# A recommendation tower on one core: splits and first turns in other slots, and the last sum in two split passes

## The edit

The first turns of period 0 come one slot later. The splits of hot tables 4 and 5 go from (0, 13) and (1, 2) to (1, 1) and (1, 3). The weights are loaded in slots 0 to 5 of period 2, added in slot 5 and split in slots 6 to 12 of that period instead of period 3. The sum with W3 took, for each half chunk, the scaled activations as TensorE's weights and a column of ones as the moving data; now the activations are split into high and low parts by an item `split`, and two passes of 256 columns are made with the column of ones as weights. The result is a row, which is stored for each chunk; before, columns were collected for seven chunks, turned at the end and stored together. Items of the perceptron move by one or two slots.

```diff
-MLP_ODD = {6: (1, "h1", 0), 9: (1, "h1", 1), 0: (2, "h2", 0), 1: (2, "h2", 1), 3: (2, "y", 0)}
+MLP_ODD = {6: (1, "h1", 0), 9: (1, "h1", 1), 0: (2, "h2", 0), 1: (2, "h2", 1), 3: (2, "split", 0), 5: (2, "y", 0)}
-MLP_LAST = {0: (2, "h2", 0), 1: (2, "h2", 1), 3: (2, "y", 0), 5: (1, "h1", 0), 7: (1, "h1", 1), 9: (1, "h1", 2)}
+MLP_LAST = {0: (2, "h2", 0), 1: (2, "h2", 1), 3: (2, "split", 0), 5: (2, "y", 0), 6: (1, "h1", 0), 8: (1, "h1", 1),
+            10: (1, "h1", 2)}
-HI_AT = {..., (0, 11): 3, (0, 13): 4, (1, 2): 5, (1, 5): 6, (1, 8): 7, (1, 11): 8, (2, 2): 9}
-LO_AT = {..., (0, 12): 3, (1, 0): 4, (1, 3): 5, (1, 6): 6, (1, 9): 7, (1, 12): 8, (2, 3): 9}
-W_LOAD_AT = {(2, 5): 0, (2, 6): 1, (2, 7): 2, (2, 8): 3, (2, 9): 4, (2, 10): 5}
-W_ADD_AT = (2, 12)
-W_HI_AT = {(3, s): s for s in range(W_ITEMS)}
-W_LO_AT = {(3, s + 1): s for s in range(W_ITEMS)}
+HI_AT = {..., (0, 11): 3, (1, 1): 4, (1, 3): 5, (1, 5): 6, (1, 8): 7, (1, 11): 8, (2, 2): 9}
+LO_AT = {..., (0, 12): 3, (1, 2): 4, (1, 4): 5, (1, 6): 6, (1, 9): 7, (1, 12): 8, (2, 3): 9}
+W_LOAD_AT = {(2, s): s for s in range(W_ITEMS)}
+W_ADD_AT = (2, 5)
+W_HI_AT = {(2, 6 + s): s for s in range(W_ITEMS)}
+W_LO_AT = {(2, 7 + s): s for s in range(W_ITEMS)}
+Y_STORE_AT = 8
 def xt_at(T):
-        out.setdefault((b + 1) * slots(T) // n - 1, []).append(b)
+        s = (b + 1) * slots(T) // n - 1
+        out.setdefault(min(s + 1, slots(T) - 1) if T == 0 else s, []).append(b)
 # SP
+            def store_y(u):
+                sp.wait_ge(y_ready, u + 1)
+                sp.dma_start(out[u * CHUNK:(u + 1) * CHUNK, :].rearrange("(a s) o -> a (s o)", a=1), y_row[:, :]
+                             ).then_inc(stored, 16)
+                    if t == 1 and s == Y_STORE_AT and c >= 2:
+                        store_y(c - 2)
 # PE
-                    pe.wait_ge(hw_ready, u + 1)
-                    for h in range(TILES):
-                        last = nc.tensor.matmul(bank[:, h:h + 1], h2[:, 0, h * P:(h + 1) * P], ones[:, :],
-                                                start=True, stop=True)
+                    pe.wait_ge(hw_lo_ready, u + 1)
+                    nc.tensor.matmul(bank[0:1, 0:CHUNK], ones_r[:, :], h1_hi[:, 0, :], start=True, stop=False)
+                    nc.tensor.matmul(bank[0:1, 0:CHUNK], ones_r[:, :], h1_lo[:, 0, :], start=False, stop=True
+                                     ).then_inc(y_done, 1)
             mlp_item(LC - 1, "y", 0)
-            pe.wait_ge(y_ready, LC)
-            nc.tensor.transpose(ps_g[0:NTILE - TILES, 0:P], y_all[:, :], ident[:, :]).then_inc(y_turned, 1)
 # ACT, item "split"
+                    act.wait_ge(hw_ready, u + 1)
+                    nc.scalar.copy(h1_hi[:, 0, :], h2[:, 0, :]).then_inc(hw_hi_ready, 1)
 # DVE, items "split" and "y"
+                    dve.wait_ge(hw_hi_ready, u + 1)
+                    nc.vector.tensor_tensor(h1_lo[:, 0, :], h2[:, 0, :], h1_hi[:, 0, :], ALU.subtract
+                                            ).then_inc(hw_lo_ready, 1)
-                    nc.vector.tensor_copy(y_all[:, TILES * u:TILES * (u + 1)], bank[:, 0:TILES]).then_inc(y_ready, 1)
+                    if u > 0:
+                        dve.wait_ge(stored, 16 * u)
+                    nc.vector.tensor_copy(y_row[:, :], bank[0:1, 0:CHUNK]).then_inc(y_ready, 1)
 # DVE, after the last period
+            mlp_item(CHUNKS - 2, "split", 0)
+            last_z()
             mlp_item(CHUNKS - 2, "y", 0)
-            last_z()
-            dve.wait_ge(y_turned, 1)
-            nc.vector.tensor_copy(y_sb, ps_g[0:NTILE - TILES, 0:P]).then_inc(y_sb_ready, 1)
```

More of the change, by code:

```diff
@@ L112 @@
 LOAD_AT = {(0, 2): 5, (0, 4): 6, (1, 1): 7, (1, 4): 8, (1, 7): 9}
-HI_AT = {(0, 5): 0, (0, 7): 1, (0, 9): 2, (0, 11): 3, (0, 13): 4, (1, 2): 5, (1, 5): 6, (1, 8): 7, (1, 11): 8, (2, 2): 9}
-LO_AT = {(0, 6): 0, (0, 8): 1, (0, 10): 2, (0, 12): 3, (1, 0): 4, (1, 3): 5, (1, 6): 6, (1, 9): 7, (1, 12): 8, (2, 3): 9}
-W_LOAD_AT = {(2, 5): 0, (2, 6): 1, (2, 7): 2, (2, 8): 3, (2, 9): 4, (2, 10): 5}
-W_ADD_AT = (2, 12)
-W_HI_AT = {(3, s): s for s in range(W_ITEMS)}
-W_LO_AT = {(3, s + 1): s for s in range(W_ITEMS)}
+HI_AT = {(0, 5): 0, (0, 7): 1, (0, 9): 2, (0, 11): 3, (1, 1): 4, (1, 3): 5, (1, 5): 6, (1, 8): 7, (1, 11): 8, (2, 2): 9}
+LO_AT = {(0, 6): 0, (0, 8): 1, (0, 10): 2, (0, 12): 3, (1, 2): 4, (1, 4): 5, (1, 6): 6, (1, 9): 7, (1, 12): 8, (2, 3): 9}
+W_LOAD_AT = {(2, s): s for s in range(W_ITEMS)}
+W_ADD_AT = (2, 5)
+W_HI_AT = {(2, 6 + s): s for s in range(W_ITEMS)}
+W_LO_AT = {(2, 7 + s): s for s in range(W_ITEMS)}
 HEAD_DENSE_SLOT = 5
+Y_STORE_AT = 8
 def w1_row(n, m):
@@ L164, in dlrm_kernel @@
         ones = sb("ones", [P, 1])
+        ones_r = sb("ones_r", [P, 1], F32R)
         row_no_i = sb("row_no_i", [P, 18], I32)
@@ L196, in dlrm_kernel @@
         h2 = sb("h2", [P, M2, CHUNK])
-        y_all = sb("y_all", [P, NTILE - TILES])
         y_row = sb("y_row", [1, CHUNK])
         h2_stage = h2[:, :, :].rearrange("p k s -> p (k s)")
-        y_sb = dense_x[0:NTILE - TILES, 0:P]
         z_dram = nc.dram_tensor("z_dram", (2, J, NQ * NV, NQ), F32, kind="Internal").ap()
@@ L233, in dlrm_kernel @@
         ones_ready = sem("ones_ready")
+        ones_r_ready = sem("ones_r_ready")
         z_ones = sem("z_ones")
@@ L264, in dlrm_kernel @@
         hw_ready = sem("hw_ready")
+        hw_hi_ready = sem("hw_hi_ready")
+        hw_lo_ready = sem("hw_lo_ready")
         y_done = sem("y_done")
@@ L276, in dlrm_kernel @@
         y_row_ready = sem("y_row_ready")
-        y_turned = sem("y_turned")
-        y_sb_ready = sem("y_sb_ready")
         stored = sem("stored")
@@ L384, in _ @@
                 load_z(sp, NTILE - 1, k)
-            first, last = out[0:P * (NTILE - TILES), :], out[P * (NTILE - TILES):BATCH, :]
-            sp.wait_ge(y_sb_ready, 1)
-            sp.dma_start(first.rearrange("(k p) o -> k (p o)", p=P), y_sb).then_inc(stored, 16)
+            store_y(CHUNKS - 2)
             sp.wait_ge(y_row_ready, 1)
-            sp.dma_start(last.rearrange("(a s) o -> a (s o)", a=1), y_row[:, :]).then_inc(stored, 16)
-            sp.wait_ge(stored, 32)
+            sp.dma_start(out[BATCH - CHUNK:BATCH, :].rearrange("(a s) o -> a (s o)", a=1), y_row[:, :]
+                         ).then_inc(stored, 16)
+            sp.wait_ge(stored, 16 * CHUNKS)
         @block.gpsimd
@@ L471, in mlp_item @@
             def mlp_item(u, what, i):
+                if what == "split":
+                    return
                 bank = mlp_bank(u, what, i)
@@ L477, in mlp_item @@
                         pe.wait_ge(w_ready, W_ITEMS)
-                        pe.wait_ge(ones_ready, 1)
+                        pe.wait_ge(ones_r_ready, 1)
                     if i == 0:
@@ L500, in mlp_item @@
                     last.then_inc(h2_done, 1)
-                else:
-                    pe.wait_ge(hw_ready, u + 1)
-                    for h in range(TILES):
-                        last = nc.tensor.matmul(bank[:, h:h + 1], h2[:, 0, h * P:(h + 1) * P], ones[:, :],
-                                                start=True, stop=True)
-                    last.then_inc(y_done, 1)
+                elif what == "y":
+                    pe.wait_ge(hw_lo_ready, u + 1)
+                    nc.tensor.matmul(bank[0:1, 0:CHUNK], ones_r[:, :], h1_hi[:, 0, :], start=True, stop=False)
+                    nc.tensor.matmul(bank[0:1, 0:CHUNK], ones_r[:, :], h1_lo[:, 0, :], start=False, stop=True
+                                     ).then_inc(y_done, 1)
             LC = CHUNKS - 1
@@ L623, in mlp_item @@
             def mlp_item(u, what, i):
+                if what == "split":
+                    act.wait_ge(hw_ready, u + 1)
+                    nc.scalar.copy(h1_hi[:, 0, :], h2[:, 0, :]).then_inc(hw_hi_ready, 1)
+                    return
+                if what == "y":
+                    return
                 bank = mlp_bank(u, what, i)
@@ L654, in last_y @@
                 act.wait_ge(last_y_done, 1)
+                act.wait_ge(stored, 16 * LC)
                 nc.scalar.copy(y_row[:, :], ps_row[0:1, 0:CHUNK]).then_inc(y_row_ready, 1)
@@ L678, in _ @@
             act.wait_ge(iota_ready, 2)
+            act.wait_ge(ones_ready, 1)
+            nc.scalar.copy(ones_r[:, :], ones[:, :]).then_inc(ones_r_ready, 1)
             nc.scalar.copy(ps_row[:, 0:18], row_no_i[:, :]).then_inc(row_no_ready, 1)
@@ L718, in _ @@
             mlp_item(LC - 1, "h2", 1)
+            mlp_item(LC - 1, "split", 0)
             last_z()
@@ L755, in mlp_item @@
             def mlp_item(u, what, i):
-                bank = mlp_bank(u, what, i)
+                bank = None if what == "split" else mlp_bank(u, what, i)
                 if what == "h1":
@@ L769, in mlp_item @@
                                                        ALU.mult, ALU.add).then_inc(hw_ready, 1)
+                elif what == "split":
+                    dve.wait_ge(hw_hi_ready, u + 1)
```

(6 more changed lines are left out.)

## The computation

```python
e = jnp.stack([tbl_0[ids[:, 0]], ..., tbl_25[ids[:, 25]]], axis=1)
all_vecs = jnp.concatenate([dense[:, None, :], e], axis=1)          # (2048, 27, 128)
inter = jnp.einsum('bnd,bmd->bnm', all_vecs, all_vecs)
rows, cols = np.triu_indices(27, k=1)
z = jnp.concatenate([dense, inter[:, rows, cols]], axis=1)
h = jnp.concatenate([z, dense], axis=1)
h = jnp.maximum(h @ W_top1 + b_top1, 0.0)
h = jnp.maximum(h @ W_top2 + b_top2, 0.0)
y = h @ W_top3                                                       # (2048, 1)
```

## The kernel as it stood

| | before |
|---|---|
| median of three runs | 373.0 us (371.46 to 373.89) |
| the profiled execution's own time | 375.38 us |
| its span | 373.3 us |
| PE busy | 341.0 us (91%) |
| DVE busy | 245.9 us (66%) |
| ACT busy | 172.7 us (46%) |
| POOL busy | 249.3 us (67%) |
| chain that ended last | PE 84%, DMA 8%, issue 3%, ACT 2%, DVE 2%, POOL 1% |

### Its profile

The page is one execution under the profiler, slowest core; times in us unless marked ns, Lnnn a source line. Parts: engine busy times, 40 slices in busy tenths (PEclk is TensorE's granted clock), DMA queues, the critical chain, the costliest instruction groups (busy, mean ns, idle before and its releaser), DMA issues.

```text
span 373.3 us, 14083 instructions
## 1 busy us (share of the span) xinstructions
PE 341.0 (91%) x6283; PEld 320.3 (86%) x6283; DVE 245.9 (66%) x286; ACT 172.7 (46%) x334; POOL 249.3 (67%) x270
## 2 busy tenths in 40 slices
PE   1799698958799999999999989999999999999887
PEld 0688587947799999999999989898999999998786
DVE  3578479986684868676875768576784778551122
ACT  1159586643343643454444534354434534354433
POOL 5777777777776777777776777667776777765000
PEclk9999899996899999999999999999999999999989
DMA  7994389493543535364543635254453635242120
GB/s 186 248 224 103 111 216 197 113 286 113 144 107 95 140 104 133 87 139 102 137 124 100 141 106 132 67 131 109 123 139 92 146 102 137 64 118 93 23 68 1
DMA packets 50365, 46.68 MB, mean 125 GB/s; under 512 B 30641, under 2 KB 42176, under 8 KB 50306
## 3 DMA queue, kind: packets, MB, share of 16 engines
q1 hardware_dynamic: 39118, 21.27, 23.4%
q0 software_dynamic: 8384, 17.19, 18.5%
q10 hardware_dynamic: 2804, 7.34, 7.0%
HBM read 38.68 MB, written 7.09 MB: 123 GB/s over the span
## 4 chain that ended last, share of the span: by engine, by line
PE 84%; DMA 8%; issue 3%; ACT 2%; DVE 2%; POOL 1%
PE ps_hot L434 36%; PE ps_g L462 13%; PE ps_xt L445 8%; PE ps_m L467 6%; PE ps_m L469 6%; PE ps_m L468 6%; PE ps_hot L427 6%; DMA ids_b<-ids_rows 4%; DMA rows<-tbl,idx_sb 2%; DMA z_dram<-G 2%; DVE onehot L736 1%; PE ps_m L504 1%; DMA idx_sb<-idx 1%; POOL rows L409 1%; ACT tab_hi L668 1%
## 5 line engine op out<-in xcount | busy, mean ns | idle before, releaser
L409 POOL DMA_INDIRECT rows<-tbl,idx_sb x262 | 248.5, 948 | 92.3 <-issue 75.5
L736 DVE TENSOR_TENSOR onehot<-ids_b,ps_row 125x1024 fp32r<-125x1024 int32 (+1 forms) x161 | 179.1, 1147 | 25.0 <-PE ps_hot L434 21.6
L434 PE MATMUL ps_hot<-onehot,tab_hi 125*128 125x256 f32 x602 | 106.1, 296 | 2.7 <-DVE onehot L736 2.1
L434 PE MATMUL ps_hot<-onehot,tab_lo 125*128 125x256 f32 x602 | 98.5, 283 | 0.0
L434 PEld LDWEIGHTS ps_hot<-onehot,tab_hi 125*128 125x128 f32 x602 | 83.8, 193 | 4.9 <-DVE onehot L736 2.8
L434 PEld LDWEIGHTS ps_hot<-onehot,tab_lo 125*128 125x128 f32 x602 | 83.9, 192 | 0.0
L599 ACT COPY X<-ps_xt 128x512 f32<-128x512 f32 (+1 forms) x66 | 44.1, 669 | 53.9 <-PE ps_xt L445 52.4
L462 PE MATMUL ps_g<-X 128*27 128x27 f32 x3968 | 54.3, 194 | 11.5 <-ACT X L589 4.5
L462 PEld LDWEIGHTS ps_g<-X 128*27 128x27 f32 x3968 | 44.7, 106 | 23.0 <-issue 5.1
L589 ACT COPY X<-ps_hot 128x256 f32<-128x256 f32 x77 | 53.3, 692 | 8.6 <-PE ps_hot L434 6.1
L606 ACT COPY G<-ps_g 128x216 f32<-128x216 f32 x62 | 21.0, 339 | 68.4 <-PE ps_g L462 66.3
(11 more groups left out here) (69 smaller groups left out, 277.1 us busy)
## 6 DMA issues: line engine op xcount, KB each, us to landing
ids_b<-ids_rows SPq DMA_DIRECT2D x77, 128.0 KB
z_dram<-G SPq DMA_DIRECT2D x16, 432.0 KB, 2.7
rows<-tbl,idx_sb POOLq DMA_INDIRECT x262
tab_raw<-tbl ACTq DMA_DIRECT2D x7, 448.0 KB
z_raw<-z_dram SPq DMA_DIRECT2D x48, 52.0 KB
tab_raw<-tbl ACTq DMA_DIRECT2D x3, 560.0 KB
dense_x<-dense_t SPq DMA_DIRECT2D x8, 128.0 KB
z_raw<-z_dram SPq DMA_DIRECT2D x48, 6.5 KB
```

Source lines behind the costliest of these rows:

```text
L409: pool.indirect_dma_start(rows[:, k % RS, i, :], None, cold_tables[q], bass.IndirectOffsetOnAxis(ap=idx_sb[:, T, q - Q0:q - Q0 + 1], axis= ...
L434: last = nc.tensor.matmul(acc, w[0:KP, K0[q] + k, :], onehot[0:KP, n % OH, k - k0, :], start=(k == 0 and w is tab_hi), stop=(k == KT[q] - ...
L736: nc.vector.tensor_tensor(into[0:KP, n % OH, 0:k1 - k0, :], ids_b[0:KP, tn % IDS:tn % IDS + 1, :].broadcast_to([KP, k1 - k0, CHUNK]), ps_r ...
```

## On the chip

Change in run time: -1.3%.

The changed kernel takes 369.25 us (median of 8 executions, 365.68 to 370.13) beside 372.9 us before. The medians are 3.7 us apart (1.0%). The ratio, an estimate of its own and not the quotient of these medians, is 0.9874, with a 95% interval of 0.9837 to 0.9911: 1.3% faster, or 4.7 us. So the kernel is faster, and whether by more than 1% isn't settled. The profiled execution took 369.25 us, its span is 367.4 us.

The account below looks back on a forecast made before the run. TensorE was taken to bound the kernel (84% of the chain of waits), with idle spots in the first hundred microseconds: 2 + 1.7 + 4.6 - 3 + 1 + 2 - 0.3 = 8 us, counted as 6.5, giving 366.5 us, range 361.5 to 372.

Parts of the forecast that it names:

- 4.6 us leave period 3: Period 3: TensorE's waits of 2.7 us behind the first weight split and 1.9 us for the last both leave.
- 3 us come back in period 2: Period 2: six weight splits arrive where VectorE is already busy 18.86 of 21 us; 3 us taken back.
- 1 us of clock: Stretch after period 2, run at a granted clock of 0.77: fewer waits in one piece should recover 1 us.
- the first turn 2 us: Head: first turn of gathered rows stalls TensorE 2.1 us; one slot later, a one-hot piece fills the gap: 2 us.
- the table split 1.7 us: Head: first Gram group waits 3.2 us for an eviction behind table 4's split; moving that split behind it saves about 1.7 us.
- the next wait: Whole kernel: some of the 8 us sum will be caught by the following wait, so 6.5 us were counted.
- The sum over W3: Each chunk: four passes costing TensorE 0.54 us become two costing 0.24 us; 7 x 0.3 = 2 us gained.
- The end: After the last Gram: transposition and its wait go, but the split lengthens the path before the last chunk's first layer: 0.3 us lost.
- The strongest way to the other side: Period 2: VectorE falls 4 us behind, TensorE idles, clock falls two periods, weight loads delay ids: 378 us; slower by over 1%: 0.09.

## Afterwards

### Why the prediction was right, and where its sizes were off

The prediction was 366.5 us, faster by over 1%, from a sum of 8 us of gains of which it counted 6.5. Measured were 369.25 us: right in direction and inside the range of 361.5 to 372, but 2.8 us above the forecast. The gain is 3.7 us between the medians and 4.7 us by the ratio of 0.9874, where 6.5 were forecast; a second set of executions gave 4.3 us between medians and a ratio of 0.9922 (0.9879 to 0.9965). That it is over 1% isn't settled.

**The main cause of the gain is the weights' move out of period 3, and behind it the earlier first Gram product.** With the weights alone put back into their old slots the kernel takes 371.55 us instead of 368.96: 2.6 us, with an uncertainty of 1.4 us from the scatter of 11 executions each. With the first turns and table splits alone put back it takes 370.43: 1.5 us, with an uncertainty of 1.2 us, so just clear of the scatter. With the old sum over W3 put back it takes 368.81: nothing that can be measured. Together these are 4.1 of the 4.3 us that the whole change gave beside them.

*Weights: 4.6 us leave period 3, 3 us come back in period 2, 1 us of clock, together 2.6 us.* The total is the measured one, but by luck, as its terms were off both ways. The mechanism is shown: in period 3 TensorE waited 2.72 us for a Gram eviction behind ScalarE's first weight split, and 1.90 us for the last split; both waits are gone. There are ten traces, of the kernel before, the changed one (twice) and seven variants: in all four with the old slots TensorE waits 1.6 to 1.9 us for the last weight split, in none of the six with the new ones. Period 3, from the first copy of its Gram products to that of the next period's, is 3.1 us shorter (26.2 to 23.1 us, means of four and six), so 3.1 us and not 4.6 left it. The 3 us of VectorE in period 2 were over-sized: period 2 grew by 0.9 us (19.1 to 20.0), with one wait of 1.58 us for a one-hot among the splits. Part of VectorE's busy share there may not have been a limit, as it also waited 1.4 us for ids at the period's end in the kernel before; no run tests that. The 1 us of clock did not come: the granted clock over the two windows from 63 to 105 us had a mean of 0.88 before and has 0.885 after. The period lengths give 2.2 us in sum. One thing does not fit and stays open: moved alone, into the kernel before, the weights gave 1.2 us by the medians (ratio 0.9981, 0.9947 to 1.0015).

*Head: the first turn 2 us and the table split 1.7 us, 3.7 us.* This is the step that was mis-sized. The table split gave what was forecast, or a little more: the wait before the first Gram product fell from 3.19 to 1.18 us. The later turn gave about half: TensorE still waited 0.66 us for the gathered rows (2.05 before), and the last turn of that period came 0.9 us earlier. Over the traces the first Gram eviction (ScalarE's copy of a period's first group of products) came 3.2 us earlier (43.5 to 40.2 us), but at that of the next period 0.8 us were left (64.9 against 64.1, leaving out a variant that loads hot table 8 earlier), and the time shows 1.5.

The prediction looked at what waits in front of the first Gram product and not at what is issued behind it. In the profiled execution of the changed kernel the Gram store went out 1.9 us earlier, but the load of hot table 8 went out ahead of it instead of 0.2 us behind. The store took 6.4 us against 3.1, so the ids behind it were asked for 1.4 us later than before; VectorE waited 1.80 us for them, and its one-hots started only 0.9 us earlier than before. TensorE, after waits of 1.13 us for gathered rows and 1.55 us for the one-hots, ran at 0.50 of its clock, the lower level, from 60 to 66 us; 16 passes took 3.79 us instead of 2.35, and the next first Gram eviction came 1.0 us later than before.

That the place of this load matters is shown by issuing it two slots earlier: the store landed in 4.1 us, VectorE, with the same work before it done within 0.2 us, did not wait for the ids, and period 1 fell from 24.9 us (22.5 in a second trace) to 21.3, the length it had before the change. The kernel took 366.07 us; by the ratios that is 0.9 to 2.7 us less than the changed one.

Two things limit this account. In the second trace of the changed kernel the store was late too (5.4 us), yet VectorE waited only 0.88 us for the ids and the clock stayed at 1.00, so the lowered clock does not come with every execution. And with the turns and table splits moved alone the store took 3.6 us, VectorE did not wait for the ids there, and period 1 still took 22.7 us; what held it there was argued from one wait of VectorE (1.33 us for ScalarE's copy of a split) and not tested. A late store cost little where the head was not early: in two kernels with the old head the load went out just ahead as well and the store took 5.3 us, yet period 1 took 21.4 and 21.6 us. The prediction's allowance of 1.5 us for what "the next wait" catches was right in kind and too small.

*The sum over W3: 0.54 to 0.24 us in each of seven chunks, 2 us.* The passes cost what was worked out (two of 0.12 us where four took 0.54), and the traces show 1.2 us from period 4 to 14 (225.5 to 224.4, ranges overlapping). The time shows no gain: 372.29 us with this part alone beside 372.29 before, 368.81 us without it beside 368.96 with it. So this term, 2 of the 8 us, is the second that was over-sized. Where the 1 to 2 us go isn't settled; with intervals of 0.4% a gain of 1 us isn't excluded.

*The end: 0.3 us lost.* From the last period's first Gram eviction to the end it takes 35.4 us with the new sum (mean of six traces) and 35.7 with the old (four): no loss.

*The strongest way to the other side*, weight loads that delay the ids, so that TensorE idles and its clock falls, was the right mechanism in the wrong period: it was a table load, in period 1, the clock was low for 6 us and not for two periods, and it took back part of the gain rather than more than all of it.

### What to carry to other kernels

A wait that is taken away from the head of a pipeline is worth only what the next shared resource lets through: follow the earlier work to the next transfer that it triggers, and look which other transfers are issued within a microsecond of it. Where a bulk load that nobody waits for yet goes out just ahead of a store on which the next period hangs, try it some microseconds earlier; here that was worth 1 to 3 us. And where one execution scatters by more than a part is worth, leave each part out of the whole beside the whole on one chip; parts timed alone, each with an interval as wide as its effect, did not tell them apart here, and even left out, only the weights came well clear of it.

### What was not expected of the hardware

How long a 432 KB store took went with the order of two issues less than a microsecond apart. In three of the ten traces the table load went out 0.2 us behind the store, and the store's way to the next issue took 3.1 to 3.6 us; in six it went out 0.04 to 0.6 us ahead, and it took 5.3 to 6.8 us; 5 us ahead, it took 4.1. No run swaps this order and nothing else, and the load of hot table 9, which follows the store by 2.0 to 3.0 us in all ten traces, isn't separated from it. The Trainium skill, "DMA: Bandwidth & Descriptors", section "Queues, rings and completion order", says that each DMA engine takes turns between the queues that have work for it, packet by packet; by that rule alone one would expect both orders to slow the store alike, and the traces don't show that; what sets the two apart stays open.
